# The head of a four-layer image kernel: piecewise image load, GpSimd for the upper half of the shifted copy, and the first tile's offsets inside the table's loop

## The edit

The image is loaded in three pieces (6, 6 and 4 tiles) on ScalarE's queue, in parallel with the weights on SyncE's, and the statistics of each piece are taken by VectorE in the first block, before the engines meet; the table of the square root is loaded there too. The filling of `xn` moves out of the first norm's stage: ScalarE writes the lower half inside the conv's loop and GpSimd writes the upper half beside it, tile by tile, and TensorE waits for each tile. In the table's loop GpSimd again writes the upper half in place of VectorE, and for image 0 VectorE takes the right entries over from ScalarE. That loop is cut into one of two passes and six passes written out, without a meeting between them; into these go the first tile's offset conv, bias, turn, store, load and index arithmetic. The second tile's offsets are computed behind the start of the gathers.

```diff
-PROLOGUE = (Stage(("conv_norm", "shift"), 1, 1, NORM), Stage(("conv",), IT, 1, 3), Stage(("table_norm",), 1, 1, NORM),
-            Stage(("table", "shift_part"), IT, 1, 5), Stage(("offsets",), 1, 1, 5))
+PROLOGUE = (Stage(("conv_norm",), 1, 1, NORM), Stage(("conv", "conv_shift"), IT, 1, 3), Stage(("table_norm",), 1, 1, NORM),
+            Stage(("table", "table_shift"), 2, 1, 5, 0, False),
+            Stage(("table", "table_shift", "first_conv"), 1, 1, 5, 2, False, False),
+            Stage(("table", "table_shift", "first_bias", "first_turn"), 1, 1, 5, 3, False, False),
+            Stage(("table", "table_shift", "first_store"), 1, 1, 5, 4, False, False),
+            Stage(("table", "table_shift", "first_load"), 1, 1, 5, 5, False, False),
+            Stage(("table", "table_shift", "first_index"), 1, 1, 5, 6, False, False),
+            Stage(("table", "table_shift"), 1, 1, 5, 7, True, False))
+SECOND = (Stage(("second_offsets",), 1, 1, 5),)
...
     start()
+    alone(SECOND, 0)
...
-                sp.dma_start(xb, x[:, 0:IMG]).then_inc(xb_in, 16)
...
+            @block.scalar
+            def _(act):
+                for q in range(3):
+                    part = slice(X_TILES[q] * TILE, X_TILES[q + 1] * TILE)
+                    act.dma_start(xb[:, part], x[:, part]).then_inc(x_in[q], 16)
+                act.wait_ge(wk_ready, 1)
+                nc.scalar.activation(gtmp[:, 4:5], zero[:, 0:1], ACT.Sqrt, bias=zero[:, 0:1])
...
+                def piece_stats(q):
+                    dve.wait_ge(x_in[q], 16)
+                    for t in range(X_TILES[q], X_TILES[q + 1]):
+                        nc.vector.bn_stats(stats[:, t:t + 1, :], xb[:, t * TILE:(t + 1) * TILE]).then_inc(gn_tiles, 1)
+
+                piece_stats(0)
+                piece_stats(1)
                 dve.wait_ge(composed, 1)
...
+                piece_stats(2)
...
+                def shift_upper(t):
+                    nc.gpsimd.tensor_scalar(xn[C:P, 4 * t + 1:4 * t + 5, 1:W + 1],
+                                            xb[C:P, t * TILE:(t + 1) * TILE].rearrange("p (h w) -> p h w", w=W),
+                                            gn[C:P, 0:1], gn[C:P, 1:2], ALU.mult, ALU.add).then_inc(upper, 1)
+
+                pool.wait_ge(gn_done, 1)
+                pool.wait_ge(padded, 1)
+                for t in range(TB):
+                    shift_upper(t)
+                pool.wait_ge(upper, TB)
                 for m in range(MCH):
...
                 pool.wait_ge(wk_ready, N_ZERO + MCH * K9)
+                pool.wait_ge(gn_done, 2)
+                for t in range(TB):
+                    shift_upper(t)
+                pool.wait_ge(upper, 2 * TB)
...
-                def shift_part(b, i):
-                    yield 3
+                def lower_part(b, i):
+                    yield 1
                     for u in range(2):
                         nc.scalar.activation(xn[0:C, ds(8 * i + 4 * u, 4), 1:W + 1], xt(2 * i + u, slice(0, C)),
                                              ACT.Identity, scale=gn[0:C, 0:1], bias=gn[0:C, 1:2]).then_inc(lower, 1)
...
                         t = 2 * i + u
+                        if b == 0:
+                            pe.wait_ge(lower, t + 2)
+                            pe.wait_ge(upper, t + 1)
                         pe.wait_ge(conv_added, b * TB + t + 1)
...
+                def first_conv(b, i):
+                    yield 4
+                    pe.wait_ge(lower, lowers[0] + 4)
+                    pe.wait_ge(upper, uppers[0] + 4)
+                    conv_offsets(b, 0)
+
+                def first_turn(b, i):
+                    yield 4
+                    turn_offsets(b, 0)
+
+                def second_offsets(b, i):
+                    yield 0
+                    conv_offsets(b, 1)
+                    turn_offsets(b, 1)
...
                         nc.vector.tensor_copy(ent[u][:, :, :, 0, :], src).then_inc(entries, 1)
+                        if b == 0:
+                            src = pixel_bank(b, u, 1).rearrange("p (y g c) -> p g y c", y=8, g=G)
+                            nc.vector.tensor_copy(ent[u][:, :, :, 1, :], src).then_inc(right_entries, 1)
...
-                def start():
+                def first_index(b, i):
+                    yield 4
                     next_image(0)
                     indices(0)
+
+                def start():
                     for r in range(ROWS):
                         give_indices(r, r)
                         give_weights(r, r)
```

More of the change, by code:

```diff
@@ L66 @@
         "ln1_w", "ln1_b", "ln2_w", "ln2_b", "b_off", "b_gate"]
-Stage = namedtuple("Stage", "flows steps parts phases first end", defaults=(0, True))
+Stage = namedtuple("Stage", "flows steps parts phases first end join", defaults=(0, True, True))
 NORM = 15
-PROLOGUE = (Stage(("conv_norm", "shift"), 1, 1, NORM), Stage(("conv",), IT, 1, 3), Stage(("table_norm",), 1, 1, NORM),
-            Stage(("table", "shift_part"), IT, 1, 5), Stage(("offsets",), 1, 1, 5))
+PROLOGUE = (Stage(("conv_norm",), 1, 1, NORM), Stage(("conv", "conv_shift"), IT, 1, 3), Stage(("table_norm",), 1, 1, NORM),
[7 more added lines that the diff above has]
+SECOND = (Stage(("second_offsets",), 1, 1, 5),)
 OFFSETS = (Stage(("offsets",), 1, 3, 5, first=1), Stage(("offsets",), 2, 2, 5, first=4))
@@ L121, in enter @@
     def enter(stage, b):
-        if stage.flows:
+        if stage.flows and stage.join:
             meet()
@@ L137, in alone @@
             if count == 1:
-                weave(*(f(b, 0) for f in flows))
+                weave(*(f(b, stage.first) for f in flows))
             elif stage.flows[0] == "close":
@@ L308, in build @@
         loaded, composed, wk_ready = sems("loaded", "composed", "wk_ready")
-        (xb_in,) = sems("xb_in")
+        (xb_in, gn_tiles) = sems("xb_in", "gn_tiles")
+        x_in = (xb_in, *sems("x_in1", "x_in2"))
+        X_TILES = (0, 6, 12, TB)
         N_LOAD, N_ZERO = 11, 4
@@ L313, in _ @@
             def _(sp):
-                for dst, src in ((mat[:], mats), (vec[:], vecs), (kt, conv_kt), (w0, conv_w), (offw[:], off_w),
-                                 (gw[:], gate_w), (dw, dw_w), (pw, pw_w), (dwb, dw_b), (base0[:], base_loc),
+                for dst, src in ((kt, conv_kt), (w0, conv_w), (mat[:], mats), (vec[:], vecs), (pw, pw_w), (dwb, dw_b),
+                                 (dw, dw_w), (offw[:], off_w), (gw[:], gate_w), (base0[:], base_loc),
                                  (gbase[:], base_idx)):
                     sp.dma_start(dst, src).then_inc(loaded, 16)
-                sp.dma_start(xb, x[:, 0:IMG]).then_inc(xb_in, 16)
                 sp.wait_ge(loaded, 16 * N_LOAD)
+            @block.scalar
[5 more added lines that the diff above has]
+                nc.scalar.activation(gtmp[:, 4:5], zero[:, 0:1], ACT.Sqrt, bias=zero[:, 0:1])
             @block.gpsimd
             def _(pool):
-                for t in (wk, zero[:], stt[0][:], stt[1][:]):
+                for t in (zero[:], wk, stt[0][:], stt[1][:]):
                     nc.gpsimd.memset(t, 0.0).then_inc(wk_ready, 1)
@@ L361, in build @@
         (met,) = sems("met")
-        gn_tiles, gn_aggr, gn_mean, gn_diff, gn_second, gn_var, gn_sdev, gn_done = sems(
-            "gn_tiles", "gn_aggr", "gn_mean", "gn_diff", "gn_second", "gn_var", "gn_sdev", "gn_done")
+        gn_aggr, gn_mean, gn_diff, gn_second, gn_var, gn_sdev, gn_done = sems(
+            "gn_aggr", "gn_mean", "gn_diff", "gn_second", "gn_var", "gn_sdev", "gn_done")
         padded, lower, upper, conv_p, conv_added, x1_out = sems(
@@ L378, in build @@
         turned_full, full_ready = sems("turned_full", "full_ready")
-        padded_c, edges_zeroed = sems("padded_c", "edges_zeroed")
+        (padded_c,) = sems("padded_c")
         bands_out = sems(*(f"bands_out{l}" for l in range(3)))
@@ L659, in close_end, with offsets_one, second_offsets_end, first_load @@
                         sp.wait_ge(res_out[u], 16 * round_of(b, TB // flight(b), u) + 1)
+                def offsets_one(b, t):
+                    yield 4
+                    sp.wait_ge(off_o, b * TB + t + 2)
+                    sp.dma_start(offs[b, :, 4 * t:4 * t + 4, :].rearrange("w h o -> w (h o)"), ot).then_inc(offs_out, 16)
+                def second_offsets_end(b, parts):
+                    sp.wait_ge(offs_out, 16 * 2 + 1)
+                def first_load(b, i):
+                    yield 0
+                    sp.wait_ge(offs_out, 16 + 1)
+                    load_offsets(0, 0, 0)
                 def load_offsets(n, b, i):
@@ L668, in store_pairs @@
                     sp.dma_start(x2[:, ds(2 * n * W, 2 * W)], xs[:].rearrange("p a w -> p (a w)")).then_inc(x2_out, 16)
-                def start():
-                    load_offsets(0, 0, 0)
                 def step(n, b, i):
@@ L695, in _ @@
                     sp.sem_inc(a, 1)
-                drive(sp, meet, step, start,
+                drive(sp, meet, step, lambda: None,
```

(90 more changed lines are left out.)

## The computation

```python
x = x + L0(_gn(x))     # 3x3 conv, 64 -> 64, bias, then a 64x64 matrix
x = x + L1(_gn(x))     # deformable 3x3, G=2 groups (below)
x = x + L2(_gn(x))     # focal modulation: depthwise 3, 5, 7 taps, gates, layer norm
x = x + L3(_gn(x))     # triangle product over k, layer norms, gate

# L1, for each group g of 32 channels
xi = x[..., g * Cg:(g + 1) * Cg]
offsets = _conv_same(xi, off_w[g], off_b[g])              # 3x3 conv, 18 values a pixel
loc = clip(grid + kernel_grid + offsets)                  # 9 places a pixel
sampled = _bilinear_sample(xi, loc)                       # 4 neighbours each, gathered
s = _conv_same(sampled, dw_w[g], dw_b[g], groups=Kin)     # depthwise 3x3
s = _conv_same(s, pw_w[g], pw_b[g])                       # pointwise
```

## Baseline

| what | value |
|---|---|
| median time of 3 runs | 12371.41 us (12371.2 to 12372.86) |
| profiled execution | 12375.1 us, its span 12373.3 us |
| busy share of the span | GpSimd 71%, TensorE 63%, VectorE 42%, ScalarE 13% |
| the chain of work that ended last | GpSimd 68%, issue 23%, TensorE 4% |
| conv's loop, 52 to 141 us | TensorE busy 85.02 of 89.00 us, GpSimd 0 |
| table's loop, 145 to 186 us | TensorE busy 23.41, VectorE 19.21, ScalarE 30.88, GpSimd 0 of 41.00 us |
| 186 to 211 us | TensorE busy 13.93, VectorE 6.14, ScalarE 1.37, GpSimd 0 of 25.00 us |

### One profiled run, no edit

How to read it: one execution, slowest core, us unless ns; L and a number is a source line. 1 busy time by engine, 2 the same in 40 slices (tenths; PEclk the granted TensorE clock), 3 DMA queues, 4 the chain that set the end, 5 groups by cost and what they waited for, 6 DMA issues and landing times.

```text
span 12373.3 us, 133594 instructions
## 1 busy us (share of the span) xinstructions
PE 7826.9 (63%) x46178; PEld 6378.0 (52%) x46178; DVE 5178.4 (42%) x6138; ACT 1654.1 (13%) x2837; POOL 8754.7 (71%) x9269
## 2 busy tenths in 40 slices
PE   5766667666467765554457775655457776655488
PEld 3554455545457644444447654444446664444474
DVE  3344444443344444343344444343344444344333
ACT  1011111110011112110001111210001111211015
POOL 3777777777777777777777777777777777777700
PEclk8887778877678877776678877777678887877689
DMA  2333334333244422432234422332224432343271
GB/s 86 102 88 97 111 89 111 105 94 102 73 125 160 130 66 78 115 95 61 67 102 146 167 68 71 100 110 71 57 80 146 171 93 64 92 112 91 62 248 56
DMA packets 878254, 1255.70 MB, mean 101 GB/s; under 512 B 183384, under 2 KB 663320, under 8 KB 860248
## 3 DMA queue, kind: packets, MB, share of 16 engines
q0 software_dynamic: 294912, 604.57, 19.2%
q1 hardware_dynamic: 512216, 601.04, 14.4%
q10 hardware_dynamic: 70912, 47.20, 1.2%
HBM read 1069.49 MB, written 245.50 MB: 106 GB/s over the span
## 4 chain that ended last, share of the span: by engine, by line
POOL 68%; issue 23%; PE 4%; DVE 1%; DMA 1%; ACT 0%; POOLq 0%; PEld 0%; SPq 0%; PEldq 0%; ACTq 0%; DVEq 0%
POOL gathered L471 68%; PE stage L1033 2%; PE stage L926 1%; DVE srow L1561 0%; DMA gathered<-table,idx 0%; PE acc L926 0%; DVE gathered L1554 0%; PE pt L926 0%; POOLq L469 0%; PE wtb L926 0%; PE acc L1175 0%; PEld acc L1175 0%; PE stage L988 0%; POOLq L467 0%; POOLq L477 0%
## 5 line engine op out<-in xcount | busy, mean ns | idle before, releaser
L471 POOL DMA_INDIRECT gathered<-table,idx x9216 | 8730.2, 947 | 2979.2 <-issue 2801.6
L1175 PE MATMUL acc<-stt,room 128*128 128x128 f32 (+1 forms) x30600 | 4372.0, 308 | 234.6 <-ACT stt L901 234.6
L1175 PEld LDWEIGHTS acc<-stt,room 128*128 128x128 f32 (+1 forms) x30600 | 4220.1, 221 | 543.5 <-ACT stt L901 341.5
L1164 PE MATMUL pt<-mat,srow 128*128 128x128 f32 x2048 | 507.2, 394 | 3682.6 <-DVE srow L1561 3682.2
L1164 PEld LDWEIGHTS pt<-mat,srow 128*128 128x128 f32 x2048 | 327.5, 196 | 3882.9 <-DVE srow L1561 3870.6
L1530 DVE COPY idx<-idxn 128x18 uint32<-128x18 uint32 x512 | 98.1, 192 | 5195.8 <-DMA gathered<-table,idx 5187.5
L1561 DVE TENSOR_REDUCE srow<-gathered 128x576 f32<-128x2304 f32 x512 | 2081.1, 4065 | 0.1
L1554 DVE TENSOR_TENSOR gathered<-gathered,wtb 128x2304 f32<-128x2304 f32 x512 | 1306.1, 2551 | 63.0 <-DMA gathered<-table,idx 62.6
L901 ACT ACTIVATE stt<-pt 128x512 f32<-128x512 f32 x512 | 305.9, 597 | 5968.0 <-PE pt L1164 5965.6
L926 PE MATMUL stage<-room,mat 128*128 128x512 f32 (+1 forms) x1360 | 791.4, 712 | 296.6 <-DVE room L1425 70.8
L1033 PE MATMUL stage<-room 128*128 128x128 f32 x7680 | 890.2, 278 | 12.8 <-DMA room<-toep 10.6
(11 more groups left out here) (206 smaller groups left out, 3931.7 us busy)
## 6 DMA issues: line engine op xcount, KB each, us to landing
gathered<-table,idx POOLq DMA_INDIRECT x9216
room<-toep SPq DMA_DIRECT2D x64, 1792.0 KB, 19.0
room<-toep SPq DMA_DIRECT2D x64, 1280.0 KB, 11.5
room<-toep SPq DMA_DIRECT2D x64, 768.0 KB
table<-room SPq DMA_DIRECT2D x64, 512.0 KB, 2.9
toep<-in_taps SPq DMA_DIRECT2D x128, 224.0 KB
toep<-in_taps SPq DMA_DIRECT2D x128, 160.0 KB
room<-in_x SPq DMA_DIRECT2D x4, 4096.0 KB
```

What stands on the lines that cost most here:

```text
L471: nc.gpsimd.indirect_dma_start(gat[r][:, k % K9 * G + k // K9, :], None, table[b].rearrange("(n e) -> n e", e=PAIR), bass.IndirectOffsetOn ...
L1164: ins = nc.tensor.transpose(pt[:, m, :], srow[r % 2][:, m * P:(m + 1) * P], M["ident"])
L1175: ins = nc.tensor.matmul(acc[a][:, 0:W], wk[0:kk, m, dx, block_at * C:block_at * C + P], stt[s][0:kk, m, dx:dx + W], start=start and m == ...
```

## A guess before measuring

The prediction took 9216 gathers to bound the kernel, untouched by the change, so head savings should pass through: 4.5 + 1.3 + 9.5 + 24 - 4 = 35 us, giving 12336 us, between 12324 and 12350.

## On the chip

New time over old: 0.9975, so close to no change.

The kernel takes 12341.59 us (median of 11 runs, 12337.97 to 12343.38) against 12372.02 us before in the same comparison: 30.4 us less, a ratio of 0.9975 with a 95% interval of 0.9966 to 0.9984.

A forecast was written before the change was run, and what follows sets the result against it.

The forecast's parts named there:

- what the head gives up reaches the end one for one: Ahead of the first gather, at 211.5 us before: time saved there should shorten the whole kernel by the same amount.
- The rival, gathers that run slower beside the moved work: At the gathers: 4 ns more on each of 9216 takes 37 us back, 12373 us; chance of within 0.2%: 0.10.
- the copy, 9.5 us: Before the first conv matmul: TensorE needs two lower tiles and one upper, 2 to 3 us, so 9.5 us are saved.
- the offsets, 24 us saved less 4 us that the table's loop takes longer: Between table's loop and first gather: offsets and first indices save 24 us; taking them into the loop loses 4 us.
- each pass "still" waits for its store: In the table's loop: ScalarE gets lighter, but each pass still waits for its store; 4 us lost in all.
- GpSimd's copy hides: In conv and table's loops: 1 to 1.5 us for 512 columns, ceiling 3.4 us, hidden in both.
- the statistics, 4 to 5 us saved: In the head: statistics, 9.5 us in the open before, move into the first block, saving 4 to 5 us.
- the last four tiles' share: In the first block's statistics: about 2.4 us for these tiles stays behind the weights' chain.
- the weights that land later through sharing the DMA engines: In the first block: the image shares the DMA engines with the weights, which may land a few us later.
- the table load: In the head: the table load of the square root saves 1.3 us.

## Afterwards

### Why the prediction was right in its total and wrong in one term

**The main cause of the result.** The time fell from 12372.0 to 12341.6 us because the first of 9216 gathers starts at 181.75 us in place of 211.48 us, 29.7 us earlier, while the gathers and what follows them stay as they were (947 ns each in both traces). Of the 29.7 us the largest part, 19.5 us, lies between the second norm and the first gather, where the first tile's offset conv, store, load and index arithmetic went into the table's loop and the second tile's behind the start; 10.0 us come from letting the first conv start after the first tiles of the shifted copy, 1.5 us from loading the square root's table early, and 1.4 us from a conv loop that happened to run shorter. Loading the image on a second queue beside the weights cost more than its earlier statistics saved and gave 2.7 us back. These are differences of event times in the two traces, and they add up: 19.5 + 10.0 + 1.5 + 1.4 - 2.7 = 29.7. Two of them were undone alone: with the offsets behind the table's loop again the kernel took 12365.2 us, and with TensorE waiting for the whole copy 12355.4 us, against 12345.3 us for the changed kernel with only its weights reordered, on the same chip: 19.9 and 10.0 us. Of the 19.5 us, 1.4 us belong to the lighter work of ScalarE and VectorE in the table's loop: with the offsets behind it that loop took 38.9 us in place of 40.3 us before. The early table load was not undone alone; its 1.5 us are read from the two traces.

**Right: what the head gives up reaches the end one for one.** The prediction said that the gathers bound the kernel and that the change touches none of them. In three runs, against the changed kernel with its weights reordered, the first gather moved by -6.9 us (image issued behind the weights), +10.6 us (conv waiting for the whole copy) and +19.6 us (offsets behind the table's loop), and the median by -7.1, +10.0 and +19.9 us. The rival, gathers that run slower beside the moved work, did not come: they took 947 ns in every trace.

**Right: the copy, 9.5 us.** It measured 10.0 us. The first conv matmul came 2.2 us after the copy's start (40.64 to 42.82 us), as forecast with 2 to 3 us, where before it came 11.9 us after it.

**Right: the offsets, 24 us saved less 4 us that the table's loop takes longer.** Net 20 us, measured 19.5 us. The loop took 45.3 us in place of 40.3 us, 5 us longer (3.8 us in three further traces with the same loop, where it took 44.1 us), and the stretch behind it shrank by 24.6 us. In the new form without the offsets in it the loop takes 38.9 us. The prediction said that each pass "still" waits for its store. That holds for the new loop, where without the offsets in it 13 of VectorE's waits between 145 and 172 us ended with a store, 11.3 us in total; before, none did between 147 and 182 us, and VectorE waited 18.6 us for TensorE and TensorE 13.1 us for ScalarE. So relieving ScalarE and VectorE took only 1.4 us off the loop.

**Right: GpSimd's copy hides.** Forecast at 1 to 1.5 us a tile with a ceiling of 3.4 us, it took 0.76 us (12.15 us for 16 tiles), under the conv's 5.15 us a tile, and was done 12 us into the 45 us of the table's loop.

**Wrong: the statistics, 4 to 5 us saved.** They cost 2.7 us. The prediction knew both halves of this term, the last four tiles' share and the weights that land later through sharing the DMA engines, but sized the second at "a few us". It was 9.85 us: the wait for the weights ended at 19.72 us in place of 9.87 us. The sum is then 9.52 us of statistics removed, 2.47 us of them left behind the weights' chain and 9.85 us of delay, a loss of 2.8 us, which is the 2.7 us of the trace. That it is the image beside the weights was shown by two runs. With the image issued behind the weights on the same queue the wait ended at 10.61 us, the statistics then saved 4.0 us against before, and the kernel took 12338.2 us; with the image left where it is and the weights in their old order the wait ended at 19.72 us again, and the kernel took 12345.3 us, 7.1 us more. In the first 10 us the image moved 2.36 MB and the weights 0.41 MB. The Trainium skill, "DMA: Bandwidth & Descriptors", section "Queues, rings and completion order", says that each DMA engine serves the queues that have work in turn, one packet of each at a time; the trace agrees in that the weights advance beside the image instead of ahead of it, with 112 packets of weights to 208 of the image in those 10 us. The trace of before had what was needed to size it: the DMA engines were already busy with weights from 2 us on (87% of the first 10 us), and the image is 4.2 MB against 2.0 MB of weights. Of the changed kernel's 6.2 MB the last weights landed at the very end, at 19.7 us.

**Luck, in both directions: the two loops.** The prediction had no term for the conv's loop. It was 1.4 us shorter (87.9 against 89.3 us). The trace shows TensorE's conv matmuls at the start of the loop 0.85 us apart and then 0.43 us: the switch comes 3.3 us after the start in the changed kernel and 5.8 us after it in the kernel before. In three other runs from the same start (image behind the weights, weights in their old order, offsets behind the table's loop) it came 5.0, 5.3 and 6.1 us after, with loops of 88.8, 89.0 and 89.4 us. The granted clock reads 1.00, the full 2.4 GHz, through the whole stretch in each of them, so that column does not show the slow matmuls. This is scatter between executions, not a gain of the change. The Trainium skill, "TensorE: Matmul & The Clock Gate", section "Part 1: The HAM clock gate", says that the number of slow matmuls at a start varies from run to run of one kernel; the traces agree as far as four kernels with the same conv and the same 3.04 us pause ahead of it can show it. In the changed kernel's profile the table's loop in turn was 1.2 us longer than in three others (45.3 against 44.1 us), with 6.5 against 5.3 us in the offset conv, so the two nearly cancel.

**The total.** 35 us were forecast, and the medians differ by 30.4 us. In the traces' 29.7 us to the first gather, the statistics were 7.2 us less than forecast and the offsets 0.5 us less; the copy was 0.5 us more, the table load 0.2 us more, and the conv's loop added its 1.4 us. With the statistics at what they measured the prediction's own sum is 28 us.

### What to carry to other kernels

Before moving a big load ahead of or beside small ones, ask which of the two the first wait needs. Here a second queue started the image 5.7 us earlier (0.74 in place of 6.40 us) but added no room on DMA engines that were busy for 87% of the first 10 us, and putting the image behind the weights was worth 7.1 us. So weights that gate the first compute should go first, unless what the early image unlocks is worth more than the delay. When a head precedes a long stretch bound by one engine, find the first instruction of that engine in both traces; here its shift was the result to within 1 us in every run, and each part of the head can be priced by the events ahead of it. Price each part from several executions where its own scatter is over 1 us.

Relieving the engines that a loop waits for helps only as far as the next limit. Here it took 1.4 us off the loop of 40.3 us, and then the stores to the table set the pace; but the room that it left took in other work cheaply. The first tile's six offset matmuls, a store and load through DRAM and 5 us of arithmetic cost 5.2 to 6.4 us inside the loop. Behind it, with the second tile's offsets too, the stretch took 23.8 us.

### What the hardware showed that was not expected

- The weights landed 9.85 us later with the image on another queue, though the DMA engines were already about as busy before (85% of the first 10 us with the image beside, 87% with it behind): the matrices took 14.7 us from issue to landing in place of 4.2 us.
- GpSimd scaled and shifted a 64x512 float32 tile in 0.76 us, while the same kind of operation on 128x64 took 0.42 us: eight times the columns, on half the partitions, for 1.8 times the time. ScalarE took 0.71 us for the lower half, and VectorE 0.55 us for the upper half before.
- The time from the start of TensorE's conv loop to the switch from 0.85 to 0.43 us a matmul varied from 3.3 to 6.1 us between executions with the same 3.04 us pause ahead of it. The granted clock reads 1.00 throughout. A gain of 1.4 us in one profile of a stretch that starts after a pause is thus no evidence by itself.
